# VectorE's 32 attention steps written out instead of looped

**Profiler page.** How to read it: one execution, slowest core, us unless ns; L and a number is a source line. 1 busy time by engine, 2 the same in 40 slices (tenths; PEclk the granted TensorE clock), 3 DMA queues, 4 the chain that set the end, 5 groups by cost and what they waited for, 6 DMA issues and landing times.

```text
span 2507.2 us, 53383 instructions
## 1 busy us (share of the span) xinstructions
PE 2271.4 (91%) x16667; PEld 2002.6 (80%) x16667; DVE 1816.3 (72%) x4317; ACT 1126.1 (45%) x2384; POOL 760.1 (30%) x1559
## 2 busy tenths in 40 slices
PE   4679999999999999999999999678599999999998
PEld 4568878888878878878888888666589999999887
DVE  5577777778778778778778787457766767666554
ACT  2334344344344344344344344355545545555442
POOL 0113333333332332332332333200144443433332
PEclk9889999999999999999999999865799999999999
DMA  5312112212112112112112112389554454544440
GB/s 186 99 34 48 40 35 46 41 35 48 39 35 48 39 35 48 39 35 48 39 35 48 39 35 44 113 282 307 189 196 162 151 169 159 179 150 151 149 126 17
DMA packets 355983, 232.67 MB, mean 93 GB/s; under 512 B 247788, under 2 KB 330096, under 8 KB 346640
## 3 DMA queue, kind: packets, MB, share of 16 engines
q1 hardware_dynamic: 303312, 199.55, 27.4%
q0 software_dynamic: 11280, 29.31, 4.1%
q10 hardware_dynamic: 41264, 2.51, 1.1%
HBM read 175.40 MB, written 57.67 MB: 93 GB/s over the span
## 4 chain that ended last, share of the span: by engine, by line
PE 49%; DVE 25%; issue 11%; POOL 6%; DMA 3%; ACT 3%; SPq 1%; POOLq 1%; DVEq 1%; ACTq 0%
PE ps_inva L782 9%; PE ps_invb L782 9%; PE ps_back L782 8%; PE ps_back L2069 5%; PE ps_back L2086 4%; PE ps_front L1969 3%; PE ps_back L2025 3%; DVE state L1746 3%; DVE dT L1637 2%; DVE rows L1809 2%; DVE xi L1698 2%; DVE xi L1692 2%; DVE yi L1691 2%; DVE o_s L1767 1%; DVE yi L1697 1%
## 5 line engine op out<-in xcount | busy, mean ns | idle before, releaser
L2025 PE MATMUL ps_back<-state,kqT_t 128*128 128x128 f32 x1024 | 152.9, 311 | 58.2 <-DVE r_s L1726 57.0
L2025 PEld LDWEIGHTS ps_back<-state,kqT_t 128*128 128x128 f32 x1024 | 145.5, 222 | 65.4 <-DVE r_s L1726 60.3
L646 DVE TENSOR_TENSOR w_lo<-w_raw,w_hi 128x512 fp32r<-128x512 f32 x288 | 190.1, 688 | 3.9
L782 PE MATMUL ps_back<-w_hi,eh_hi 128*128 128x256 f32 x624 | 180.1, 289 | 3.2 <-DVE eh_lo L656 3.2
L782 PE MATMUL ps_back<-w_hi,eh_lo 128*128 128x256 f32 x624 | 176.4, 283 | 0.0
L782 PE MATMUL ps_back<-w_lo,eh_hi 128*128 128x256 f32 x624 | 176.4, 283 | 0.0
L734 ACT ACTIVATE w_hi<-w_raw 128x512 fp32r<-128x512 f32 x288 | 169.6, 626 | 0.0
L1387 ACT ACTIVATE kqT_t<-ps_front 128x512 f32<-128x512 f32 x128 | 70.5, 595 | 191.3 <-PE ps_front L1962 191.3
L746 ACT ACTIVATE sact<-ps_inva 128x512 f32<-128x512 f32 (+1 forms) x96 | 49.8, 519 | 236.0 <-PE ps_inva L782 211.8
L1363 ACT ACTIVATE v_s<-ps_front 128x512 f32<-128x512 f32 x64 | 38.1, 595 | 229.3 <-PE ps_front L782 229.3
L1363 ACT ACTIVATE g_s<-ps_front 128x512 f32<-128x512 f32 x64 | 38.3, 599 | 225.0 <-PE ps_front L782 214.7
(11 more groups left out here) (391 smaller groups left out, 6989.3 us busy)
## 6 DMA issues: line engine op xcount, KB each, us to landing
w_raw<-wts_d SPq DMA_DIRECT2D x72, 1024.0 KB
wts_d<-prep SPq DMA_DIRECT2D x96, 256.0 KB, 3.9
dT<-alphaT_d SPq DMA_DIRECT2D x32, 512.0 KB, 3.7
prep<-L_ffn_W_gate_dram SPq DMA_DIRECT2D x32, 256.0 KB, 3.2
prep<-L_ffn_W_up_dram SPq DMA_DIRECT2D x32, 256.0 KB, 3.7
prep<-L_ffn_W_down_dram SPq DMA_DIRECT2D x32, 256.0 KB, 4.7
x_all<-L_attn_x_dram SPq DMA_DIRECT2D x4, 1024.0 KB, 10.6
hTr<-hT_d SPq DMA_DIRECT2D x32, 128.0 KB, 3.7
```

The costliest lines, as they stand in the source:

```text
L646: V.tensor_tensor(piece(w_lo[p], m).bitcast(F32R), piece(w_raw, m), piece(w_hi[p], m), ALU.subtract).then_inc(split[n], 1)
L782: ins = MM(out_, w[a].bitcast(F32R), x[b].bitcast(F32R), start=start and n == 0, stop=stop and n == 2)
L2025: last = MM(ps[:, h * DK:(h + 1) * DK], left(g * HG + h), right(g * HG + h), start=True, stop=True)
```

**Old kernel.**

- time, median of 3: 2502.62 us (2500.7 to 2507.19)
- profiled execution: 2508.98 us, span 2507.2 us
- PE busy: 2271.4 us, 91%, 16667 matmuls
- DVE busy: 1816.3 us, 72%, 4317 instructions
- ACT busy: 1126.1 us, 45%
- POOL busy: 760.1 us, 30%
- DMA, mean: 93 GB/s

**Reference program.**

```python
# B 8, S 512, D 256, heads H 8, DK = DV = 128
x = x + attn(layernorm(x))
# attn: q, k, v = silu(h @ W), q and k l2-normed, beta, alpha per token and head
def step(Sst, inp):
    q_t, k_t, v_t, a_t, b_t = inp
    Sst = Sst * a_t[..., None, None]
    kv = einsum('bhd,bhde->bhe', k_t, Sst)
    delta = (v_t - kv) * b_t[..., None]
    Sst = Sst + einsum('bhd,bhe->bhde', k_t, delta)
    o_t = einsum('bhd,bhde->bhe', q_t, Sst) * scale
    return (Sst, o_t)
# o -> rms_norm, gate, @ Wo; then y = square(relu(m @ W_fc)) @ W_proj
x = x + ffn(layernorm(x))   # 8 experts, top 2 by a Sinkhorn router
```

**Change tried.** VectorE's loop over steps 1 to 28 is replaced by a Python loop that writes all 32 steps out, with the same flags for the first and the last steps. The wait values and the slices that depended on the loop's index are now constants. The other four engines keep their loops.

```diff
@@ -1871,13 +1871,8 @@
             dve.wait_ge(vg_hi_ready, 4 * KD + 1)
             V.tensor_tensor(wproj_lo[:, :, :].bitcast(F32R), wproj, wproj_hi[:, :, :], ALU.subtract).then_inc(vg_split, 1)
             pair_products(0), pair_inverse(0)
-            step(0, 0, True, True, False)
-            with dve.Fori(0, PAIRS - 1) as i:
-                for p in range(2):
-                    step(2 * i + p + 1, 1 - p, True, True, True)
-            step(TILES - 3, 1, True, True, True)
-            step(TILES - 2, 0, True, False, True)
-            step(TILES - 1, 1, False, False, True)
+            for t in range(TILES):
+                step(t, t % 2, t + 1 < TILES, t + 2 < TILES, t > 0)
             ch = Chain(dve, late_dve)
             dve.wait_ge(os_ready, TILES)
             dve.wait_ge(ss_ready, 2 * TILES)
```

**Forecast.** TensorE was taken as busiest in the middle steps, with VectorE bounding those where it jumps back. Removing 13 back edges at 5.6 us, 73 us in all, from 2502.6 gave 2430 us, range 2418 to 2456.

**Effect.** The edit saved 2.4% of the run time.

| | before | after |
|---|---|---|
| median | 2501.82 us (2500.70 to 2507.19, 4 runs) | 2442.06 us (2436.61 to 2447.21, 4 runs) |
| ratio | | 0.9757, 95% interval 0.9731 to 0.9782 |
| span of the profiled execution | 2507.2 us | 2434.9 us |
| PE busy | 2271.4 us (91%) | 2233.0 us (92%) |
| DVE busy | 1816.3 us (72%) | 1815.7 us (75%) |

The kernel became 60 us faster. The profiled execution after is the shortest of its four runs, and the profiled one before, 2508.98 us, is longer than any of its four, so the two spans differ by more, 72 us; medians are used for the size and the traces for the place.

What follows compares the result with a forecast made beforehand.

Steps and rivals of the forecast that it cites:

- the two idle times of VectorE: Middle steps where VectorE jumps back: waits before ssk and r_s, 23.8 and 32.0 us in all, 13 times each, bounding the step.
- What a jump back costs, 5.6 us with its refill: At each of VectorE's 13 back edges: 5.6 us, more than the two gaps' bare 4.3 us.
- the refill behind them and to the clock: After the two gaps: the chain refills and TensorE's granted clock is 0.97 against 1.00, raising 4.3 us to 5.6.
- the gain would be 73 us, at 2430: Whole kernel: 13 back edges at 5.6 us each removed, 73 us in all, from 2502.6 to 2430 us.
- waits against registers become waits on constants, worth little: VectorE's waits in the steps: a change worth little where TensorE has 1.2 us of slack.
- The steps that the sum was checked on, 29 and 30: Steps already written out: 88.2 us for two, against 93.84 us per loop iteration, giving the price of a back edge.
- the other engines' jumps would cost little: Loops of TensorE, ScalarE, GpSimd and SyncE remain; their jumps may eat part of the gain, no size given, little expected.
- The strongest way to slower, straight code that arrives late in each step: VectorE's 32 written-out steps: a gap in each of 28 steps instead of 13, giving 2587 us; slower had chance 0.02.

**Why the prediction was right, and where its sum was off.**

**The cause.** VectorE's loop of two steps is 317 instructions per iteration, and its code lay across four blocks of 128 instructions. At each of the 13 jumps back the target had left VectorE's instruction memory. It was read again, 8192 bytes at a time: 60 reads from 300 to 1400 us, about five per iteration. The target lay two instructions ahead of the end of its block, so a jump waited twice, 1.8 and 2.5 us on average. Written out, the code is read ahead in a straight line, 21 reads in the same stretch, and the waits are gone. What shows it: the old loop left whole, but moved on by 8 or 60 instructions so that it covers three blocks, reads nothing again and takes 2430.3 and 2432.5 us against 2505.95 and 2502.75; moved on by 78, so that it reaches into a fourth, it reads again, 60 times in the stretch, and takes 2459.2 us. The prediction took the price of the idle times from the lengths of the steps and did not say what happens in them, so moving the loop lay outside its view.

**That the two idle times of VectorE lie on the path, 13 times:** right. With them TensorE's 14 waits for r_s, 57.0 us, shrank to one of 1.6, and the long steps of about 50 us went to 44.4.

**What a jump back costs, 5.6 us with its refill:** right within 0.5 us. With the loop made of four steps, and so 6 jumps, the kernel took 2466.0 us, with one of 14 steps and one jump 2435.5, so 6.1 us each; the old loop moved on by 8 instructions, where only the waits at the jumps went, gained 75.7 us, or 5.8 for each of 13. The two idle times alone, 4.3 us, would have been too little, and the prediction put the rest to the refill behind them and to the clock. The clock gives most of it: behind each of the 13 jumps TensorE's granted clock fell (0.76 from 741 to 748 us), and with the loop moved on by 78 instructions a step in which it fell took 46.8 us against 45.4 for one at 1.00. These 1.4 us and the 4.3 make 5.7. This addition is an estimate, as no run held the clock alone.

**That the gain would be 73 us, at 2430:** too high. It was 60 us, at 2442. This is the term that was mis-sized: I took the steps free of a jump to go on at 44.0 to 44.1 us, "waits against registers become waits on constants, worth little". They were worth something, on the wrong side: the steps took 44.4 us as a mean. Over 26 steps that is 26 x 0.4 = 10 us of the missing 13. In the loop of 14 steps with register waits, and in the old loop moved on by 8 or 60 instructions, the steps stayed at 44.0 us. The steps that the sum was checked on, 29 and 30, waited on constants before the change already and took 88.1 us together, 88.2 after it, where two middle steps took 88.8: they are hardly slowed by constants, so they could not show the 0.4 us. The other 3 us are within the spread of the runs (2436.6 to 2447.2).

The trace has the place of the 0.4 us: VectorE and GpSimd slow each other where they meet, and without the register instructions VectorE starts one of its instructions about 0.09 us earlier against GpSimd's. The durations of two instructions (line, engine, ns min/median/max, first and last start), before and then after:

```profile
L1249 POOL TENSOR_SCALAR mrow_r<-mrow_r x93: 267/267/268, 195.2 to 1595.7; 128x1 f32<-128x1 f32 x93
L1809 DVE TENSOR_SCALAR rows<-rows,bag,xrow_r x32: 412/1326/1416, 216.8 to 1652.2; 128x256 f32<-128x256 f32 x32
```

```profile
L1249 POOL TENSOR_SCALAR mrow_r<-mrow_r x93: 264/266/504, 189.9 to 1523.4; 128x1 f32<-128x1 f32 x93
L1809 DVE TENSOR_SCALAR rows<-rows,bag,xrow_r x32: 413/1792/1801, 211.4 to 1579.1; 128x256 f32<-128x256 f32 x32
```

In the timeline before, VectorE's subtraction into hT_lo starts 0.10 us behind one of GpSimd's root steps (L1249), which takes 0.27 us. After, it starts 0.01 us behind it, and the root step takes 0.50. That is so in 28 steps of 30:

```profile
710.60 0.27 POOL L1249 TENSOR_SCALAR mrow_r<-mrow_r 128x1 f32<-128x1 f32 x1 [0.21 <-POOL mrow_r L1248]
710.70 0.44 DVE L1839 TENSOR_TENSOR hT_lo<-hTr,hT_hi 128x256 fp32r<-128x256 f32 x1 [1.08 <-ACT hT_hi L1368]
```

```profile
679.54 0.50 POOL L1249 TENSOR_SCALAR mrow_r<-mrow_r 128x1 f32<-128x1 f32 x1 [0.21 <-POOL mrow_r L1248]
679.55 0.45 DVE L1839 TENSOR_TENSOR hT_lo<-hTr,hT_hi 128x256 fp32r<-128x256 f32 x1 [0.98 <-ACT hT_hi L1368]
```

So mrow_r comes 0.24 us later, and VectorE's wait for it grows; before and after:

```profile
DVE rows L1784 <- POOL mrow_r L1251: 41.9, 31, 4.1
```

```profile
DVE rows L1784 <- POOL mrow_r L1251: 50.6, 31, 4.1
```

L1809 runs beside GpSimd's 1.9 us product v_s in both kernels. Before, it took 1.33 us in every middle step; after, it meets the product at another point and takes 1.40 us in 9 of the 26 middle steps, 1.79 in 16 and 0.76 in one. The steps with 1.40 are 44.27 us long as a mean, those with 1.79 are 44.49: so the first collision goes with some 0.25 us of a step and the second with 0.2 in the steps that have it. That the two engines collide is read from these rows. That the constants are what brings them together is shown by all eight kernels: in both with constants (the change, and the change with near jumps put in) hT_lo starts under 0.02 us behind the root step and the steps take 44.4 us; in all six with register waits in these steps it starts 0.09 to 0.12 us behind, no root step is long, and the steps free of a jump take 44.0. Step 30 has no hT_lo, and in step 29 it starts 0.36 to 0.38 us behind, with constants in both kernels; what sets it there is open. No run moved this overlap alone.

**That the other engines' jumps would cost little:** right. ScalarE, GpSimd, SyncE and TensorE kept their loops, and steps with and without their jumps take the same time after, within 0.1 us. Their bodies are not read again in the middle steps: with the old loop moved on by 8 instructions all five loops ran from 300 to 1400 us with one instruction packet in all.

**The strongest way to slower, straight code that arrives late in each step:** did not come. Code is read once for each 128 instructions, every 53 us, ahead of its use. The time lay inside the range of 2418 to 2456 us.

**What to carry to other kernels.**

An idle time that ends with issue right behind a loop's jump, once per iteration, was code being read again here: count the engine's instructions in an iteration and look at the packets of the instruction queue in a stretch of the loop. Writing the loop out removed it, but so did moving the loop until it covered one block less, and here that was 10 us better and left the code short. (Shortening the body should do the same; no run tried it.) A loop near the limit can gain or lose by a few unrelated instructions ahead of it: 76 us with 8 against none, 27 us with 78 against 60. So compare two versions of such a kernel only with their instruction reads beside their times. And the last steps are a poor stand-in for the middle ones where they do less work: of the two used to check the sum here, one has no hT_lo at all.

**What the runs showed of the hardware.**

- VectorE's instructions come in reads of 8192 bytes, 128 instructions. A loop body of 317 instructions stayed in its memory across three blocks (nothing read) and did not across four (five reads per iteration); the limit is known only as lying between these two.
- From a jump to the next instruction it was 0.3 us where nothing had to be read; where code had to be read, it was 2.8 to 3.1 us, and a second wait (2.5 us) came two instructions later where the next block began there.
- TensorE's granted clock fell behind each of the 13 jumps that made it wait (0.76 from 741 to 748 us, so in part at 1.2 GHz instead of 2.4, after 4.10 busy us in 6.40), and a step with such a fall took 46.8 us against 45.4 for one without.
- Waits on constants removed 103 instructions per iteration from VectorE and made its steps 0.4 us longer, through collisions with GpSimd. A GpSimd operation on 128x1 took 504 ns instead of 267 where a VectorE operation on 128x256 with two inputs started within 0.02 us of it, and 267 where that started 0.09 to 0.12 us behind. A VectorE operation on 128x256 beside GpSimd's 1.9 us product took 1.33 us, or 1.40 to 1.79, by where the two met.
